# A new issue order in the attention stage of a fused two-block kernel: five groups of small products a stretch

## The edit

The lists of all four compute engines in the attention stage are put in a new order. On TensorE a stretch now holds the small products in five groups (`sums` 0 to 3; three parts of `scores`; `carried` with the last part of `scores`; `weighed`; `features`), where it held them in ten. To make that possible the work of a job is shifted against the stretches: `keys_turned` and `sums` come one stretch later, as does `output_weights(.., 1)`; the feed-forward part begins in the stretch of `f` and goes on in that of `g`. On VectorE `causal` 1 comes ahead of `causal` 0, `values_by_block` goes behind the scan, and the division and the second normalisation go to the end of the stretch; the transposes of the result now wait on the semaphore that the division raises. On GpSimd the residual rows wait for the scan of job p. There is one more stretch at the end. Operations, shapes and buffers stay as they were.

In the two `slot` functions of ScalarE and TensorE only the new order is shown (the lines that go out are those printed above).

```diff
@@ -1349,14 +1349,15 @@
                 self.chunk = self.batch * CPB + self.half * GC
                 self.part = 2 * self.group + self.t // 2
-        VALUES, KEYS, QUERIES = 1, 2, 3
-        VALUES_IN, KEYS_SQUARED, KEYS_IN, QUERIES_IN, QUERIES_SQUARED = 1, 2, 3, 4, 5
+        KEYS, QUERIES, VALUES = 1, 2, 3
+        KEYS_SQUARED, KEYS_IN, QUERIES_SQUARED, QUERIES_IN, VALUES_IN = 1, 2, 3, 4, 5
         KEY_FEATURES, QUERY_FEATURES, KEYS_BY_TOKEN, KEYS_MASKED = 1, 2, 3, 4
-        BY_BLOCK, BY_TOKEN, MASKED = 1, 2, 3
-        XT_PLACED, CARRY_PLACED = 1, 2
+        BY_TOKEN, MASKED, BY_BLOCK = 1, 2, 3
+        FIRST_DIVIDED, DIVIDED, FIRST_TURNED, TURNED = 1, 2, 3, 4
+        CARRY_PLACED, XT_PLACED = 1, 2
         MOD_COUNTED, MOD_SHIFTED = 1, 2
         job = lambda n: Job(n) if 0 <= n < JOBS else None
-        SLOTS = range(JOBS + 3)
+        SLOTS = range(JOBS + 4)
         FIRST = job(0)
         PARTS = (slice(0, 4), slice(4, 7), slice(7, TROWS))
@@ -1507,10 +1508,11 @@
                     dve.wait_ge(out_ready, p.n * 2 + i + 1)
                     st.done(nc.vector.tensor_scalar(den[p.s][:, half, :], o[:, :, :, DH], ATTN_EPS, None, ALU.add))
                     st.done(nc.vector.reciprocal(den[p.s][:, half, :], den[p.s][:, half, :]))
-                    st.done(nc.vector.tensor_tensor(att[p.s][:, half, :, :], o[:, :, :, 0:DH],
-                                                    den[p.s][:, half, :].unsqueeze(3).to_broadcast([P, 8, HQ, DH]), ALU.mult))
+                    nc.vector.tensor_tensor(att[p.s][:, half, :, :], o[:, :, :, 0:DH],
+                                            den[p.s][:, half, :].unsqueeze(3).to_broadcast([P, 8, HQ, DH]), ALU.mult).then_inc(att_ready, 1)
                 def turned(p, i):
+                    dve.wait_ge(att_ready, p.n * 4 + (DIVIDED if i else FIRST_DIVIDED))
                     nc.vector.transpose(attT[:, i * G // 2:(i + 1) * G // 2].bitcast(U32),
                                         kf[p.s][:, i * G // 2:(i + 1) * G // 2].bitcast(U32)).then_inc(att_ready, 1)
@@ -1568,17 +1570,7 @@
                                             pair(a.s, 1 - i).rearrange("p (g i) -> p g i", i=SUB),
                                             cst(k, "causal").unsqueeze(1).to_broadcast([P, 8 * HQ, SUB]), ALU.mult).then_inc(weight_ready, 1)
-                def slot(a, p, f, g, then):
-                    if a:
-                        values_by_block(a)
-                    if p:
-                        divided(p, 0)
-                        divided(p, 1)
-                        turned(p, 0)
-                    if g:
-                        second_normalised(g)
-                    if p:
-                        turned(p, 1)
+                def slot(a, p, f, then):
                     if a:
                         values_by_token(a)
                     if then and then.l == 0:
@@ -1593,25 +1585,29 @@
                         tile_statistics(0, range(TROWS))
                         tile_means(0)
                         tile_shift(0)
+                        tile_statistics(1, range(TROWS))
+                        tile_means(1)
                     if p:
                         first_normalised(p)
                     if then and then.l == 0:
                         mod_shifted(then)
                     if a:
                         states(a)
+                        values_by_block(a)
+                        causal(a, 1)
+                        causal(a, 0)
                     elif p:
                         weights_copied(1)
-                    elif f:
-                        tile_statistics(1, range(TROWS))
-                        tile_means(1)
                     if f:
                         second_sum(f)
-                    if a:
-                        causal(a, 0)
-                    if f:
                         second_statistics(f)
                     if a:
-                        causal(a, 1)
+                        divided(a, 0)
+                        divided(a, 1)
+                        turned(a, 0)
+                        turned(a, 1)
+                    if f:
+                        second_normalised(f)
                 def cleared(s):
@@ -1716,8 +1712,8 @@
                 def queries_in(a):
                     act.wait_ge(kqv_ready, a.n * 3 + QUERIES)
+                    nc.scalar.activation(sqq[a.s], bank(1 - a.s, 0), ACT.Square, bias=col(BQ, a.l), scale=SCALE).then_inc(kqv_taken, 1)
                     nc.scalar.activation(qs[a.s], bank(1 - a.s, 0), ACT.Identity, bias=col(BQ, a.l), scale=SCALE).then_inc(kqv_taken, 1)
-                    nc.scalar.activation(sqq[a.s], bank(1 - a.s, 0), ACT.Square, bias=col(BQ, a.l), scale=SCALE).then_inc(kqv_taken, 1)
                 def carried_in(a):
                     nc.scalar.activation(state[a.s][:, :, 0], carry[a.l][a.t][:], ACT.Copy, scale=keep[:, a.half:a.half + 1]).then_inc(xT_taken, 1)
@@ -1757,52 +1753,51 @@
                     act.wait_ge(hid_ready, f.n * FT + t + 1)
                     nc.scalar.activation(hidden[f.w][:, t, :], bank(f.w, 2 + t % 2), ACT.Relu, bias=k.bf1[:, f.l, t:t + 1]).then_inc(hid_taken, 1)
+                def slot(a, p, f, g):
+                    if p:
+                        values_in(p)
+                    if g:
+                        rectified(g, 0)
+                    if p:
+                        key_features(p)
+                        query_features(p)
+                        keys_by_token(p)
+                    if f:
+                        first_deviation(f)
+                    if a and a.l == 0 and a.n:
+                        mod_deviation(a)
+                    if g:
+                        rectified(g, 1)
+                    if f:
+                        carried_out(f)
+                    if a:
+                        carried_in(a)
+                    if p:
+                        masked_keys(p)
+                    if g:
+                        rectified(g, 2)
+                        rectified(g, 3)
+                    if g and not f:
+                        tile_deviation(0)
+                        tile_normalise(0, 0)
+                        tile_normalise(0, 1)
+                        tile_normalise(0, 2)
+                    if a and a.l == 0 and a.n:
+                        mod_normalise(a)
                     if f:
                         between(f)
                     if a:
                         modulated(a)
                         keys_in(a)
+                        queries_in(a)
                     if g:
                         second_deviation(g)
                 mod_deviation(FIRST)
                 mod_normalise(FIRST)
                 act.wait_ge(cols_scaled, 1)
                 for i in SLOTS:
+                    slot(job(i), job(i - 1), job(i - 2), job(i - 3))
                 tiles()
             @block.gpsimd
@@ -1834,13 +1829,15 @@
                         nc.gpsimd.indirect_dma_start(k.tile_rows[g.batch], bass.IndirectOffsetOnAxis(ap=at, axis=0),
                                                      k.x[:, g.chunk + c, :], None).then_inc(scattered[order.index(g.batch)], 16)
-                def slot(a, p, g):
+                def slot(a, p, f, done):
+                    if done and done.l == L - 1:
+                        added_to_x(done)
+                    if p:
+                        pool.wait_ge(state_ready, p.n + 1)
+                    if f:
+                        middle_kept(f)
                     if a:
                         input_kept(a)
-                    if g and g.l == L - 1:
-                        added_to_x(g)
-                    if p:
-                        middle_kept(p)
                 def tile_scaled(i):
                     n, u = unit(i)
@@ -1900,17 +1897,17 @@
                     last.then_inc(xT_ready, 1)
                 def values(a):
-                    pe.wait_ge(xT_taken, a.n * 2 + XT_PLACED)
                     if a.n > 2:
                         pe.wait_ge(second_added, a.n - 2)
                     mm(bank(a.s, 1), k.wv[:, a.l, :], xT[:], start=True, stop=True).then_inc(kqv_ready, 1)
                 def keys(a):
+                    pe.wait_ge(xT_taken, a.n * 2 + XT_PLACED)
                     mm(bank(a.s, 0), k.w4[:, WK, a.l, :], xT[:], start=True, stop=True).then_inc(kqv_ready, 1)
                 def queries(a, p):
                     if p:
-                        pe.wait_ge(weight_ready, p.n * 2 + 2)
+                        pe.wait_ge(weight_ready, p.n * 2 + 1)
                     mm(bank(1 - a.s, 0), k.w4[:, WQ, a.l, :], xT[:], start=True, stop=True).then_inc(kqv_ready, 1)
                 def values_turned(a):
@@ -1928,10 +1925,9 @@
                 def features(a, p):
                     if p:
-                        pe.wait_ge(att_ready, p.n * 2 + 1)
+                        pe.wait_ge(att_ready, p.n * 4 + DIVIDED)
                     pe.wait_ge(kqv_taken, a.n * 5 + QUERIES_IN)
```

(63 more changed lines are left out.)

## The program it belongs to

```python
def favor(x, omega):                      # 16 heads of 8 channels, 8 features a head
    xs = x * dh ** (-0.25)
    u = jnp.einsum('bshd,dm->bshm', xs, omega)
    h = 0.5 * jnp.sum(xs * xs, axis=-1, keepdims=True)
    return jnp.concatenate([jnp.exp(u - h), jnp.exp(-u - h)], axis=-1) * m ** (-0.5)

for l in range(3):                        # x is 8 x 1024 x 128
    q, k, v = (heads(out @ W[l] + b[l]) for W, b in ((Wq, bq), (Wk, bk), (Wv, bv)))
    Qf, Kf = favor(q, omega[l]), favor(k, omega[l])
    # causal: S += k v^T, z += k;  num = q S, den = q z;  a = num / (den + 1e-6)
    a = causal_linear_attention(Qf, Kf, v).reshape(B, S, D) @ Wo[l] + bo[l]
    h = layer_norm(out + a, ln1_g[l], ln1_b[l])
    y = relu(h @ W1[l] + bf1[l]) @ W2[l] + bf2[l]       # 128 -> 512 -> 128
    out = layer_norm(h + y, ln2_g[l], ln2_b[l])
```

## Where the time went without the edit

| what | value |
| --- | --- |
| time of the launch, median of 3 | 1752.26 us |
| time of the profiled execution | 1753.58 us |
| its span | 1751.8 us |
| TensorE matmul busy | 1491.5 us (85%) |
| VectorE busy | 1331.5 us (76%) |
| ScalarE busy | 1031.4 us (59%) |
| GpSimd busy | 737.9 us (42%) |
| TensorE from 560 to 1640 us | 1036.8 us busy of 1080, granted clock 0.99 to 1.00 |

### One profiled run, no edit

One profiled execution on the slowest core, in us unless ns is written; L12 is line 12 of the kernel. 1 busy time (PEld: TensorE's weight loads), 2 busy tenths in 40 slices (PEclk: granted clock), 3 DMA queues, 4 the chain that ended last, 5 costly groups with the idle time before them and its releaser, 6 DMA issues.

```text
span 1751.8 us, 67718 instructions
## 1 busy us (share of the span) xinstructions
PE 1491.5 (85%) x29056; PEld 1034.3 (59%) x29056; DVE 1331.5 (76%) x3767; ACT 1031.4 (59%) x2163; POOL 737.9 (42%) x620
## 2 busy tenths in 40 slices
PE   6777477499948999999999999999999999999563
PEld 4344266399925666666666666666666666666442
DVE  4998677766647778788877788887778878777664
ACT  4887378366635555566655556655555665555273
POOL 0777837444513222246432235623225542223455
PEclk9888655699968999999999999999999999999877
DMA  9640012333210000000100000100000000000348
GB/s 260 135 135 1 1 66 94 119 103 102 82 30 15 4 15 3 4 9 15 22 15 3 4 3 15 27 3 15 3 3 10 15 10 3 3 3 17 95 120 246
DMA packets 89451, 80.08 MB, mean 46 GB/s; under 512 B 23248, under 2 KB 77872, under 8 KB 88896
## 3 DMA queue, kind: packets, MB, share of 16 engines
q1 hardware_dynamic: 71568, 46.37, 9.9%
q0 software_dynamic: 10848, 25.70, 5.1%
q10 hardware_dynamic: 6736, 3.66, 0.7%
HBM read 46.94 MB, written 34.01 MB: 46 GB/s over the span
## 4 chain that ended last, share of the span: by engine, by line
PE 52%; issue 7%; DVE 7%; ACT 3%; DMA 1%; POOL 0%; DVEq 0%; POOLq 0%; ACTq 0%; SPq 0%
PE psum L2018 10%; PE psum L2025 8%; PE psum L1925 5%; PE psum L1993 4%; PE psum L1949 4%; PE psum L1980 4%; PE psum L1906 3%; DVE at_state L1548 3%; PE psum L1909 3%; PE psum L1914 3%; PE psum L2003 3%; PE psum L1963 2%; DVE at_kt L1559 2%; PE psum L1919 2%; ACT ti_rows L1670 1%
## 5 line engine op out<-in xcount | busy, mean ns | idle before, releaser
L2025 PE MATMUL psum<-attn_w,at_qa 128*128 128x128 f32 x1536 | 203.3, 281 | 10.8 <-ACT at_qa L1758 10.8
L1758 ACT ACTIVATE at_qa<-psum,attn_bf 128x512 f32<-128x512 f32 x192 | 130.9, 682 | 137.6 <-PE psum L2018 137.6
L2018 PE MATMUL psum<-at_hT,attn_w 128*128 128x512 f32 x384 | 198.7, 620 | 3.3 <-ACT at_qa L1758 3.3
L2025 PEld LDWEIGHTS psum<-attn_w,at_qa 128*128 128x128 f32 x1536 | 185.9, 195 | 14.7 <-ACT at_qa L1758 11.0
L1822 POOL TENSOR_TENSOR at_xn<-at_hn,attn_rows 128x512 f32<-128x512 f32 x24 | 30.6, 1273 | 289.9 <-DVE at_hn L373 289.8
L1822 POOL TENSOR_TENSOR at_xn_of<-at_hn,attn_rows 128x512 f32<-128x512 f32 x24 | 30.5, 1272 | 276.8 <-DVE at_hn L373 276.6
L1963 PEld LDWEIGHTS psum<-at_qa,at_kb 64*64 64x64 f32 x6144 | 105.2, 137 | 60.6 <-issue 45.9
L1501 DVE STREAM_TRANSPOSE at_vb<-at_vT 32x512 uint32<-32x512 uint32 x192 | 134.6, 701 | 2.0
L1963 PE MATMUL psum<-at_qa,at_kb 64*64 64x64 f32 x6144 | 125.0, 226 | 5.5 <-DVE at_state L1548 5.4
L1567 DVE TENSOR_TENSOR at_weights<-psum,const 128x1024 f32<-128x1024 f32 x96 | 115.4, 1202 | 9.3 <-PE psum L1963 9.3
L1731 ACT ACTIVATE at_qa<-psum,const 128x512 f32<-128x512 f32 x192 | 116.0, 693 | 0.0
(11 more groups left out here) (314 smaller groups left out, 4012.4 us busy)
## 6 DMA issues: line engine op xcount, KB each, us to landing
ex_rows<-sorted_x SPq DMA_DIRECT2D x71, 129.0 KB, 2.2
ti_rows<-tile_rows SPq DMA_DIRECT2D x8, 640.0 KB
x<-in_L_attn_x SPq DMA_DIRECT2D x8, 512.0 KB, 7.2
tile_rows<-in_L_attn_x SPq DMA_DIRECT2D x8, 512.0 KB
x<-token_y POOLq DMA_DIRECT2D x8, 512.0 KB, 7.3
tile_y<-ti_rows SPq DMA_DIRECT2D x16, 192.0 KB, 2.1
out<-x ACTq DMA_DIRECT2D x12, 256.0 KB, 4.6
expert_w<-in_L_ffn_w SPq DMA_DIRECT2D x1, 2048.0 KB, 14.2
```

What stands on the lines that cost most here:

```text
L1758: nc.scalar.activation(hidden[f.w][:, t, :], bank(f.w, 2 + t % 2), ACT.Relu, bias=k.bf1[:, f.l, t:t + 1]).then_inc(hid_taken, 1)
L2018: mm(bank(f.w, 2 + t % 2), k.w1[:, f.l, t * P:(t + 1) * P], hT[:], start=True, stop=True).then_inc(hid_ready, 1)
L2025: last = mm(bank(f.w, 1)[:, c * D:(c + 1) * D], hidden[f.w][:, t, c * P:(c + 1) * P], k.w2[:, f.l, t, :], start=(t == 0 and c == 0), stop= ...
```

## Expected

TensorE was taken to bound the kernel where the change acts. Net 1.0 us less a stretch gives 48 us, and the extra stretch, filling and draining cost 2 us: 1752.3 - 48 + 2 = about 1706 us, range 1684 to 1734.

## Timing with the edit

Change in run time: -5.9%.

| | before | after |
| --- | --- | --- |
| time, median | 1751.91 us (4 runs) | 1647.09 us (1643.53 to 1650.05, 4 runs) |
| ratio | | 0.9406, 95% interval 0.9377 to 0.9435 |
| profiled execution | 1753.58 us | 1650.05 us |
| its span | 1751.8 us | 1648.2 us |
| start of the first scan | 515.1 us | 512.9 us |

The kernel is 105 us faster. Of the 103.6 us between the two spans, 97.0 lie between the first scan and the last, 2.06 us a stretch; 4.4 lie behind it, so the extra stretch at the end did not cost anything that shows.

What follows compares the result with a forecast made beforehand.

Steps and rivals of the forecast that it cites:

- The groups: TensorE: ten groups of small products become five, at 0.19 us per change there and back, 0.95 us less a stretch.
- The waits: The waits for the masked sums (0.23 us) and the second residual sum (0.39 us) should go: 0.62 us a stretch.
- The give-back by VectorE: VectorE's loop in the new order takes 22.2 to 22.8 us, becomes the bound and gives back about 0.5 us.
- filling and draining: The extra stretch and the filling and draining cost an estimated 2 us in total.
- The way that the prediction feared: VectorE's chain with the late division loops longer than 23.5 us; at 24 us, about 1780 us; chance of slower 0.10.

## Review

### Why the prediction was right and wrong

The forecast was faster, 1706 us with a range from 1684 to 1734; it is faster, at 1647 us, so the time lies below the range. It expected 1.0 us less a stretch (one pass through each engine's list, with a new job in each), and the traces show 2.06 from scan to scan. It was made of three terms. Below, an undisturbed stretch is one of the length that repeats most in the two later layers: 23.23 us before and 20.79 after.

**The groups, mis-sized: this is where it failed.** The prediction took the price of changing from big to small products and back as 0.19 us and so 0.95 us for the step from ten groups to five. It measures 1.61 us in a stretch without waits, 0.32 us a group, and it is the main cause of the result. The term is 0.66 us too small, which over 47 stretches makes 31 of the 59 us between forecast and result. The number comes from two traces that both have the short scan and no wait in the stretch: with the old order and only GpSimd's rows moved behind the scan the undisturbed stretch took 22.40 us, after the whole change 20.79 us. Added up from their chains of work, us a stretch:

| pieces | ten groups | five groups | difference |
| --- | --- | --- | --- |
| keys, queries, values | 3.17 | 2.58 | -0.59 |
| transposes | 2.19 | 1.90 | -0.29 |
| output weights | 1.09 | 0.89 | -0.20 |
| feed-forward, both halves | 7.59 | 7.78 | +0.19 |
| scores | 2.40 | 2.03 | -0.37 |
| carried | 1.34 | 1.19 | -0.15 |
| weighed | 1.50 | 1.31 | -0.19 |
| sums, features | 3.12 | 3.11 | -0.01 |

The big pieces give 0.89 us, which is 0.18 a group, as predicted. The small ones give 0.72 us, 0.14 a group, and the prediction left them out: it compared only big pieces behind a small group with big pieces in line. The same comparison was open on the small side. `weighed` takes 0.40 us for 32 records alone, 0.70 for 64 and 1.31 for 128, and 32 of 128 at the last rate would be 0.33. With three groups cut in two in the new order and nothing else changed the kernel took 41.6 us more, 0.29 us a group, so a price above 0.19 us comes with the groups alone. It is not one number: in undisturbed stretches these three groups cost 0.38 us each (20.79 to 21.92), and three groups fewer in the old order with the short scan gave 0.23 each (22.40 to 21.70). The 0.32 is the mean over the five that the change removed. The Trainium skill, "TensorEngine Tiling (Array Packing)", section Key Properties, says that changing the tiling mode drains TensorE, and these numbers agree with that in kind. `carried` and `scores` both use 64x64 weights, and between them no price shows: the part of `scores` between the two parts of `carried` takes 0.47 us for 32 records, less than the 0.52 of a third of the 96. From `carried` to `weighed` (64x64 to 128x32) one shows: the old order had 32 records of `weighed` straight behind `carried`, and they took the same 0.40 us as behind a big product. So the tiling counts, and not only big against small.

**The waits, a little larger than said.** The prediction took 0.23 + 0.39 = 0.62 us from a stretch in which first-layer input is worked on. In the more frequent stretches the wait before the values product was 0.77 us. With GpSimd's residual rows behind the scan and nothing else changed, the kernel before took 1711.3 us for 1752.4, and its undisturbed stretch fell from 23.23 to 22.40 us, so the waits were worth 0.83 us there. The mechanism that the prediction named, that the second residual sum is asked for later, is right too: with seven groups on TensorE alone, which also puts the values product later, the wait went while the scans stayed at 2.43 us. The shorter scan and the later values product are two ways to take away one wait, and together they give it only once: the undisturbed stretch is 21.70 us with seven groups, whether the scan is long or short.

**The give-back by VectorE, near in size by luck, wrong in kind.** The prediction let VectorE's loop become the bound at 22.2 to 22.8 us in every stretch and gave back 0.5 us. The undisturbed stretch is 20.79 us with TensorE's pieces end to end, and 15 of the 47 stretches are like it: in them nothing is given back. The prediction built the loop on VectorE work that contains scans of 2.0 us and more, and overlooked what moving GpSimd's rows does: all 48 scans fell to 1.43 us. But that is not what kept the loop short enough. With the wait of GpSimd taken out again the scans took 2.4 us and the undisturbed stretch was still 20.79 us. VectorE's loop was estimated too long: even with the long scan it fits into 20.79 us. Where VectorE also has the statistics of the next first-layer input, it does hold TensorE up, as one of several delays; such stretches take 22.0 to 23.0 us. After the change, the chain in one of them (start us, us, what):

```profile
1017.22 0.61 PE psum L1916 x4
1017.83 0.02 issue
1017.85 0.69 DVE at_v L1525
1018.54 0.20 DVEq L352
1018.74 0.58 DVE at_stats L351 x3
...
1019.77 0.58 DVE at_kt L1531
1020.36 0.04 issue
1020.40 1.16 PE psum L2021 x8
1021.56 0.86 PE psum L2014 x2
1022.42 1.45 PE psum L1945 x72
```

The chain leaves TensorE at the turned values, goes through VectorE's copy, the extra statistics and the first residual sum, and comes back to the feed-forward's second half. TensorE sees only the last 0.40 us of it as a wait, 13 times, 5.2 us in all. Another delay is `sums` (L1945), which takes 1.5 to 2.0 us in these stretches, mostly 1.8, and 1.23 in others; the old order has the like (1.64 against 1.24), and its cause is not shown.

Over all stretches the excess of the mean over the undisturbed stretch rose from 23.48 - 23.23 = 0.25 us to 21.42 - 20.79 = 0.63 us, a give-back of 0.38 us. Of it, VectorE's wait is 5.2 us over 47 stretches, 0.11, and pauses inside `weighed` and `sums` for which the trace shows no releaser, and which it did not have before, are another 6.4 us, 0.14. The rest is spread over stretches and not put down to one cause. That the sum came near the predicted 0.5 us is luck.

Together 1.61 + 0.83 - 0.38 = 2.06 us a stretch, over 47 stretches 97 us. This is bookkeeping and no test, since the three are differences between the same stretch times. The remaining 7 us of the span lie ahead of the first scan (2.2) and behind the last (4.4), where the prediction had charged 2 us for filling and draining.

The way that the prediction feared, the features held up by the late division until the loop is longer than 23.5 us, did not come about: the wait before the features (L1922) on the division (L1511) is 0.4 us in total between 513 and 1510 us.

### What to carry to other kernels

Where one engine alternates between two tilings of its array, count the changes and price each on both sides: compare pieces in line with pieces after a change, for the big products and for the small ones. Before pricing a wait, look at several kinds of stretch; the one at hand need not be the frequent one. Two changes that shorten the same chain or move its consumer take away one wait, and only the two together with each alone tell whether they add. Once they are in, something else may be late: in the old order with seven groups it was ScalarE's list and, for more time, a pause inside a group that no semaphore explains. Compare the mean stretch with the undisturbed one to see it.

### What the hardware showed that was not expected

A scan of 128x612 fp32 on VectorE, both inputs in SBUF, takes 1.43 us in all 48 stretches when GpSimd's tensor products are held back, and 2.43 us in most when they run beside it, up to 3.70 us. The kernel before with one semaphore wait added on GpSimd, whose scans took 2.43 us as a rule without it, shows it alone:

```profile
L1554 DVE TENSOR_TENSOR_SCAN at_state<-at_resets,at_state x48: 1432/1433/1434, 513.3 to 1577.0; 128x612 f32<-128x612 f32 x48
```

The added wait shows no cost elsewhere: that kernel is 41 us faster, and no engine but GpSimd itself waits for GpSimd in it between 513 and 1600 us. The Trainium skill, "SBUF — State Buffer", section "Who interferes with whom", says that a VectorE instruction with two SBUF inputs contends with a GpSimd instruction that reads SBUF. Its section "SBUF: two separate sides" says that whichever of the two starts first has the shared port pair for its whole length. The traces agree: the scan reads resets and states and GpSimd works on tiles in SBUF, its products taking about 1.27 us each; the usual lengthening of 1.0 us is below one such product, and the longest, 2.27 us, below two.
